# Weight passes, bias casts, key copies and diagonals of the first rounds of a gated cross-attention block put at other places in the engines' lists

## Chip, cores and metric

The kernel runs on one core of one Trainium2 chip. The metric is device time in microseconds (us). Clock figures are those that the profile shows for TensorE: 1.00 is 2.4 GHz, 0.5 is 1.2 GHz.

## What is computed

Inputs are `x` (2 x 1024 rows of 256), a context of 2 x 154 rows of 256, a weight tensor `fside` (2 x 8 heads x 1024 x 154), gates, and the weights of a feed-forward part.

```
q  = layernorm(x);  scores = q . ctx   (8 heads of 32, 154 keys)
p  = softmax(scores) * (rank of fside within its row < 32);  p = p / (sum p + 1e-5)
x1 = x + tanh(g_xattn) * (layernorm(p . ctx) * gamma + beta)
h  = bit_linear(layernorm(x1), w1)            # rows rounded to 127 steps, w1 to -1, 0, 1
h  = silu(depthwise_conv3(h) + conv_b)
out = x1 + tanh(g_ffn) * bit_linear(h, w2)
```

## The kernel before

The 2048 rows are 16 tiles of 128 rows. There is no scheduler: each engine has a list written out by hand, a function `one(i, u)` called for rounds i = -1 to 15 (unrolled), then `drain`. A round is a software pipeline: on VectorE (DVE) it finds the 32 largest of tile i, on ScalarE (ACT) it does the exponentials of tile i, while attention of tile t = i-1, the taps of tile y = i-3 and the second product of tile s = i-4 pass through TensorE (PE), ACT and GpSimd (POOL). Engines meet only by semaphores, and each engine goes through its list in order, so an instruction that waits holds all that stands behind it on that engine.

DVE has the most work. Four times for each of 8 heads it takes the 8 largest (`largest`, MAX8, L1207) and strikes them out (`knock_out`, L1213). Between these stand `row_max` (L1197, the negated row maxima that the exponentials need), `inverse` (L1248, `rden`, the first step after attention), `result_stats` (L1221, the statistics of x1), `widest_in` (L1296, the maximum of xn) and `inverse_in` (L1308). The loop that ties a round together is this: `widest_in` and `inverse_in` on DVE release the rounding of xn on ACT (L985), its turn and the first product on PE, the masks (L915), `copy_h` (L1043), the exponentials (L927) and the copies of the turned exponentials `copy_exT` (L934) on ACT; POOL multiplies mask and exponentials in `keep_top` (L441, L443), PE turns them (`exT_turn`, L635), makes the second four heads' scores (`scores`, L616) and attention (`attend`, L642, L646); then DVE has `rden`; POOL makes the scales (L415 to L422) and x1 (`add_attention`, L474, L477), and DVE the statistics.

The first rounds also carry work that is done once. For w1 (k = 0) and w2 (k = 1): `weights_abs` (L869), `weights_sum` (L591, PE), `weights` and `gate_scale` (L1178 to L1190, DVE), `weights_ratio` (L875), `weights_round` (L880), `weights_sign` (L886), `weights_turn` (L602, 16 turns on PE) and `weights_copy` (L895, L898). For the second batch's keys: `keys_turn` (L578) and `copy_keys` (L860, 8 copies). For the convolution's bias, held as three bf16 rows: `bias_cast` (L906, ACT) and `bias_rest` (L522, POOL), each needing the one before; `diagonals` (L511, POOL) makes the taps' weights, and `values` (L507) copies the context. The taps are `convolve` (L678, L680), in two halves of four chunks.

Of the kernel before, what the change touches and what calls it, by code (L numbers as in the profile page):

```python
# [34 lines left out]
def gated_block(nc, x, ctx_in, fside, g_xattn, g_ffn, gamma, beta, w1, conv_w, conv_b, w2, out):  # L35
# [19 lines left out]
    with ExitStack() as stack:  # L55
# [111 lines left out]
        def key_bank(n):  # L167
            return [ps_m[:, :], ps_o[:, :], ps_a[:, 0], ps_a[:, 1]][n]

# [211 lines left out]
        def _(pool):  # L381
# [142 lines left out]
            def one(i, u):  # L524
                v, t, s, f = 1 - u, i - 1, i - 2, i + 1
                if live(t):
                    keep_top(t, v)
                if live(s):
                    rescale_hid(s)
                if live(i - LAG_OUT - 1):  # L530
                    add_output(i - LAG_OUT - 1, v)
                if live(f):
                    mean_root(f)
                if i in (1, 2):
                    bias_rest(i - 1)
# [11 lines left out]
                if i == 1:  # L547
                    values(1)
                if live(t):
                    make_rstd(t, 1)  # L550
                    make_shift(t, 1)
                    add_attention(t)
                if live(f) and i > 0:
                    add_beta(f)
                if live(t):
                    make_rstd(t, 2)
                    make_shift(t, 2)
                    scale_diagonal(t)

            def drain():  # L560
# [11 lines left out]
        def _(pe):  # L572
# [14 lines left out]
            def weights_sum(k):  # L587
                pe.wait_ge(wabs_done, k + 1)
                if k:
                    pe.wait_ge(o_used, 1)  # L590
                pe.matmul(ps_o[:, k:k + 1], ones[:], wabs[:, k:k + 1], start=True, stop=True).then_inc(wsum_done, 1)  # L591

            def weights_turn(k):

                pe.wait_ge(wtern_done, k + 1)
                pe.wait_ge(pool_const, CONSTS)
                pe.wait_ge(exp_done, H)
                if k:
                    pe.wait_ge(kT_copied, HG * B * G)
                for n in range(2):  # L600
                    for m in range(8):
                        pe.transpose(ps_a[:, n, :].bitcast(BF16)[:, m * P:m * P + P],  # L602
                                     wtern[:, k, (8 * n + m) * P:(8 * n + m + 1) * P], ident_bf[:]
                                     ).then_inc(wT_done, 1)
# [57 lines left out]
            def convolve(s, chunks=range(HC)):  # L662
# [65 lines left out]
            def first_product(t):  # L728
# [31 lines left out]
            def attention(t, v, i=None):  # L760
                exT_turn(t, v, 0)
                if i is not None and live(i):
                    scores(i, 1)
# [15 lines left out]
            def one(i, u):  # L779
# [5 lines left out]
                if live(t):  # L785
                    attention(t, v, i)
                if i == 1:
                    weights_turn(0)
                if live(y):
                    convolve(y, range(HALF))  # L790
                if live(s):
                    turn_z(s)
                if live(f):
                    turn_q(f)
                    if not live(s):
                        scores(f, 0)
# [12 lines left out]
                if i == 1:  # L809
                    weights_sum(1)  # L810
                    pe.wait_ge(wT_copied, 2)
                    keys_turn(2)
                    keys_turn(3)
                if i == 2:
                    weights_turn(1)

# [32 lines left out]
        def _(act):  # L849
# [4 lines left out]
            def copy_keys(n):  # L854

                if n == 0:
                    act.wait_ge(kbd_zero, 1)
                act.wait_ge(kT_done, n + 1)
                for j in range(HG):
# [29 lines left out]
            def weights_copy(k):  # L889
                for n in range(2):  # L890
                    act.wait_ge(wT_done, 16 * k + 8 * n + 8)
                    blocks = ps_a[:, n, :].bitcast(BF16)
                    if k == 0:
# [157 lines left out]
            def one(i, u):  # L1051
# [27 lines left out]
                if live(t):  # L1079
                    mask(t, v, 1)  # L1080
                if live(t - 1):
                    copy_h(t - 1)
# [5 lines left out]
                if live(s):  # L1088
                    half_tanh(s)
                if i == 1:  # L1090
                    weights_sign(0)
                if i == 2:
                    weights_ratio(1)
# [5 lines left out]
                if i == 2:  # L1099
                    weights_round(1)  # L1100
                    copy_keys(2)
                    copy_keys(3)
                if live(s):
# [4 lines left out]
                if later:  # L1108
                    front_variance(f)
                if i == 1:  # L1110
                    weights_copy(0)
                if later:
                    front_norm(f)
# [15 lines left out]
                if live(t):  # L1129
                    quantise_x(t)  # L1130
                    copy_xiT(t)
                if i == 2:
                    weights_copy(1)
                if i == NT - 1:
                    half_tanh(y)
                    copy_y(y)
                if i in (0, 1, 2):
                    bias_cast(i)

# [27 lines left out]
        def _(dve):  # L1167
# [176 lines left out]
            def one(i, u):  # L1344
# [36 lines left out]
                if i == 2:  # L1381
                    weights(1)
                    gate_scale(1)
                knock_out(1, u, range(H))
# [26 lines left out]
                knock_out(3, u, range(2, 3))  # L1411
                a = scales_in(t, a)
                knock_out(3, u, range(3, 4))
                inverse_in(a)
                knock_out(3, u, range(4, 8))

# [97 lines left out]
```

## Time and profile before

| what | us |
|---|---|
| median of 3 runs (lowest, highest) | 417.27 (414.54, 420.84) |
| the profiled execution, its own time | 417.18 |
| its span, first to last instruction | 415.4 |
| DVE busy in the span | 356.9 |

The profiled execution lasts 1.78 us longer than its span. A row of the timeline gives the start, the length, engine, line, operation, what is written from what, a count, and in brackets how long the engine had been idle and what ended that. Rows on PE are modelled at their ends.

### The profile page before, as it was taken

The page shows a single profiled execution, that of the slowest core. Times are in us where ns is not written, and L with a number is a line of the kernel's source. Part 1 is how long each engine was busy: PE and PEld are TensorE (multiplying, and loading weights), DVE is VectorE, ACT ScalarE, POOL GpSimd, SP SyncE. Part 2 cuts the span into 40 slices and gives each one's busy share as a digit, 9 for nine tenths or more (in the row PEclk, how much of TensorE's full clock was granted, in tenths as well). Part 3 has the DMA queues.
Part 4 walks back from the last instruction along what each step waited for, and adds up shares of the span by engine and source line. Part 5 has one row for each costly group of instructions (what it writes and reads, how often), then busy time and mean ns, then how long its engine had stood idle before and what let it go on. Part 6 is the DMA issues. An engine that isn't in the chain of part 4 may idle for free. (4 is left out here: it accounts for less than half of the span.)

```text
span 415.4 us, 8099 instructions
## 1 busy us (share of the span) xinstructions
PE 303.2 (73%) x2228; PEld 256.7 (62%) x2228; DVE 356.9 (86%) x1838; ACT 272.2 (66%) x630; POOL 228.1 (55%) x376
## 2 busy tenths in 40 slices
PE   1547580559796969697978878787969696958794
PEld 0336360439684858586767767585858494938783
DVE  6995764837999999999989899999999999974674
ACT  4886675374668677766858595868686867572234
POOL 7427455353665757565756667676767665615100
PEclk9965565555999999989898999899999989995999
DMA  7491100200202020200102020202020200000001
GB/s 214 97 310 32 43 20 0 57 6 1 62 2 62 2 76 2 70 6 14 62 2 73 2 74 3 75 1 75 1 76 0 76 15 2 14 0 0 15 14 38
DMA packets 26760, 17.56 MB, mean 42 GB/s; under 512 B 3621, under 2 KB 26713, under 8 KB 26716
## 3 DMA queue, kind: packets, MB, share of 16 engines
q1 hardware_dynamic: 26716, 17.05, 15.1%
q8 instruction: 18, 0.29, 0.3%
q14 instruction: 26, 0.21, 0.2%
HBM read 14.95 MB, written 2.10 MB: 41 GB/s over the span
## 5 line engine op out<-in xcount | busy, mean ns | idle before, releaser
L1213 DVE MATCH_REPLACE8 wk<-top,wk 128x154 f32<-128x154 f32 x384 | 112.6, 304 | 0.0
L1207 DVE MAX8 top<-wk 128x8 f32<-128x154 f32 x384 | 93.0, 301 | 0.0
L680 PE MATMUL ps_a<-hid,diag 128*128 128x128 f32 x648 | 90.8, 291 | 0.0
L680 PEld LDWEIGHTS ps_a<-hid,diag 128*128 128x128 f32 x648 | 84.3, 198 | 1.4 <-issue 0.2
L616 PE MATMUL ps_s<-kbd,qT 128*128 128x308 f32 x124 | 49.9, 535 | 24.6 <-ACT ex L927 18.1
L616 PEld LDWEIGHTS ps_s<-kbd,qT 128*128 128x128 f32 x124 | 25.3, 226 | 36.6 <-ACT ex L927 22.6
L927 ACT ACTIVATE ex<-ps_s,negmax 128x154 f32<-128x154 f32 x124 | 46.6, 400 | 0.0
L467 POOL TENSOR_TENSOR z<-th,yrow 128x1024 f32<-128x1024 f32 x13 | 30.7, 2363 | 23.5 <-ACT th L1008 23.5
L646 PEld LDWEIGHTS ps_o<-vmain,exT 128*128 128x128 f32 x256 | 38.3, 228 | 0.0
L646 PE MATMUL ps_o<-vmain,exT 128*128 128x33 f32 x256 | 37.5, 296 | 0.0
L1213 DVE MATCH_REPLACE8 wk<-top,wt 128x154 f32<-128x154 f32 x128 | 37.1, 303 | 0.0
L635 PE MATMUL ps_b<-ident,ex 128*128 128x128 f32 x124 | 24.0, 328 | 17.5 <-POOL ex L443 17.4
L451 POOL TENSOR_TENSOR hid<-hraw,dqrow 128x1024 f32<-128x1024 f32 x15 | 35.5, 2369 | 0.7 <-ACT dqrow L1049 0.7
L441 POOL TENSOR_TENSOR ex_rem<-ex,keep 128x104 f32<-128x104 f32 x30 | 11.7, 390 | 43.6 <-ACT keep L915 40.0
L443 POOL TENSOR_TENSOR ex<-ex,keep 128x512 f32<-128x512 f32 x30 | 34.9, 1165 | 0.0
L635 PEld LDWEIGHTS ps_b<-ident,ex 128*128 128x128 f32 x124 | 18.2, 171 | 25.2 <-issue 23.7
L1207 DVE MAX8 top<-wt 128x8 f32<-128x154 f32 x128 | 29.7, 304 | 3.9 <-DMA wt<-in_fside_Bx8xSxS_dram 3.8
L1197 DVE TENSOR_REDUCE negmax<-ps_s 128x4 f32<-128x616 f32 x31 | 24.5, 792 | 9.2 <-PE ps_s L616 7.9
L934 ACT ACTIVATE exT<-ps_b 128x640 f32<-128x640 f32 x31 | 22.3, 718 | 14.3 <-PE ps_b L636 14.2
L1213 DVE MATCH_VALUE_LOAD wk<-top,wk 128x8 f32 x384 | 30.7, 80 | 0.0
L417 POOL TENSOR_TENSOR rstd<-vareps,mhalf_col 128x1 f32<-128x1 f32 x48 | 26.5, 552 | 3.8
L709 PE MATMUL ps_o<-w2T,ziT 128*128 128x256 bf16 x128 | 16.7, 274 | 15.6 <-ACT ziT L978 15.6
(171 smaller groups left out, 702.5 us busy)
## 6 DMA issues: line engine op xcount, KB each, us to landing
wt<-in_fside_Bx8xSxS_dram SPq DMA_DIRECT2D x15, 616.0 KB, 4.5
out_dram<-res SPq DMA_DIRECT2D x16, 128.0 KB, 4.4
xs<-in_x_dram SPq DMA_DIRECT2D x1, 1536.0 KB, 9.6
hid<-in_L_ffn_w_dram SPq DMA_DIRECT2D x1, 1024.0 KB, 6.9
hid<-in_L_ffn_w_dram SPq DMA_DIRECT2D x2, 512.0 KB, 4.9
wt<-in_fside_Bx8xSxS_dram SPq DMA_DIRECT2D x2, 308.0 KB, 3.5
xs<-in_x_dram SPq DMA_DIRECT2D x2, 128.0 KB, 3.3
ctx_main<-in_ctx_dram SPq DMA_DIRECT2D x2, 128.0 KB
```

Source lines behind the costliest of these rows:

```text
L417: pool.tensor_tensor(rstd[:, k:k + 1], vareps[:, k:k + 1], mhalf_col[:], ALU.pow).then_inc(rstd_done[k], 1)
L443: pool.tensor_tensor(ex[:, v, heads, 0:P], ex[:, v, heads, 0:P], keep[:, heads, 0:P], ALU.mult).then_inc(keep_done, 1)
L451: pool.tensor_tensor(hid[:, :, ds(col, P)], hraw[:], dqrow[:].unsqueeze(1).to_broadcast([P, HC, P]), ALU.mult).then_inc(hid_done, 1)
L467: pool.tensor_tensor(z[:], th[:], yrow[:], ALU.mult).then_inc(z_done, 1)
L616: mm = pe.matmul(score_ps(t, g)[:, n, 0:2 * S2], qT[:, g], kb[:, n * 2 * S2:(n + 1) * 2 * S2], start=True, stop=True)
L635: pe.transpose(exT_ps(t, g)[:, j], ex[:, v, HG * g + j, 0:P], ident[:])
L646: mm = pe.matmul(o_ps[:, h], exT[:, g, j], vmain[:, ds(batch(t), 1), h].rearrange("p a d -> p (a d)"), start=False, stop=(j == HG - 1))
L680: mm = pe.matmul(y_ps(s)[:, c], diag[:, c, k], hid[:, c, ds(col + k, P)], start=False, stop=(k == 2))
L927: act.activation(ex[:, u, h, 0:S2], score_ps(t, g)[:, j // 2, S2 * (j % 2):S2 * (j % 2) + S2], ACT.Exp, bias=negmax[:, u, h:h + 1], accum_ ...
L1197: dve.tensor_reduce(negmax[:, u, HG * g:HG * g + HG].rearrange("p (a h) -> p a h", a=2), sc, AX, ALU.max, negate=True).then_inc(max_done, 1)
L1207: found[h] = step(dve.max(top8[:, h], src[:, u, h]))
L1213: ins = dve.match_replace(wk[:, u, h], top8[:, h], src[:, u, h], KNOCKED)
```

## The change

Nothing is added or taken away; instructions stand at other places. On ACT: the first bias cast goes from the end of round 0 to that of round 1, the second from round 1 to round 2, the third into round 3 between the two `copy_exT`; w1's sign pass goes ahead of the first exponentials of round 1; w2's absolute values go ahead of w1's copy; w2's ratio and rounding go from between the copies of round 2 to behind `copy_qT`, its sign and copy to round 3; the key copies go from round 2 to the end of round 1. On PE: the turns of w1 go to between the two `exT_turn` of round 1, those of w2 from the end of round 2 into round 3 behind the first half of the taps and into `ps_b`, the key turns to behind `turn_q` of round 1. On POOL: `bias_rest` and `values(1)` go to the end of their rounds. On DVE, in every round: three of the last MAX8 go ahead of x1's statistics, and one knock-out more ahead of xn's maximum; in round 2 w2's scale goes from behind the second `row_max` to behind the first MAX8s.

```diff
         def key_bank(n):
-            return [ps_m[:, :], ps_o[:, :], ps_a[:, 0], ps_a[:, 1]][n]
+            return [ps_m[:, :], ps_o[:, :], ps_o[:, 0:S2], ps_o[:, S2:2 * S2]][n]
...
             def weights_turn(k):
+                pair = [ps_a, ps_b][k]
...
                 if k:
-                    pe.wait_ge(kT_copied, HG * B * G)
+                    pe.wait_ge(exT_copied, 6)
...
                     pe.wait_ge(cb_cast, 3)
-                    pe.wait_ge(wT_copied, 4)
+                    pe.wait_ge(wT_copied, 2)
...
                 if first(t):
                     pe.wait_ge(wT_copied, 2)
+                elif t == 2:
+                    pe.wait_ge(wT_copied, 4)
...
                 if i == 1:
-                    weights_abs(1)
+                    copy_keys(2)
+                    copy_keys(3)
                 if i == 2:
-                    weights_sign(1)
+                    weights_ratio(1)
+                    weights_round(1)
+                if i == 3:
+                    weights_copy(1)
...
                 largest(0, u, range(H))
+                if i == 2:
+                    weights(1)
+                    gate_scale(1)
                 knock_out(0, u, range(H))
...
                 knock_out(2, u, range(6, 8))
+                largest(3, u, range(0, 3))
                 a = result_stats(t)
-                largest(3, u, range(0, 1))
+                largest(3, u, range(3, 4))
                 spread(2, a)
-                largest(3, u, range(1, 8))
-                knock_out(3, u, range(0, 2))
+                largest(3, u, range(4, 8))
+                knock_out(3, u, range(0, 3))
                 a = widest_in(t)
```

Where the lists now differ, at three places. In the changed kernel a line's number is up to 7 higher than before (PE by 1 to 4, ACT by 5, DVE by 6).

ACT in round 2, before, from the first `copy_exT` on (`exT`); `hid` is where w2 is staged, `kbd` the keys, `scratch` the variance of the next tile, `qn` and `qT` its query, `att` the attention row:

```order
L934 ACTIVATE exT<-ps_b 128x640
L875 ACTIVATE hid<-hid,wscale 128x8x256
L934 ACTIVATE exT<-ps_b 128x640
L948 ACTIVATE xrow,xsum<-xs 128x256
L880 ACTIVATE hid<-hid 128x8x256
L860 ACTIVATE kbd<-ps_a 32x154 x8
L927 ACTIVATE ex,ex_rem<-ps_s,negmax 128x154 x4
L953 ACTIVATE scratch,var<-xrow,nmean_root 128x256
L960 ACTIVATE qn<-xrow,nshift,rstd 128x256
L1014 ACTIVATE att<-att,mshift,rstd 128x256
L972 ACTIVATE qT<-ps_m 128x256
L886 ACTIVATE wtern<-hid 128x2048
```

The same stretch of ACT in the changed kernel:

```order
L939 ACTIVATE exT<-ps_b 128x640 x2
L953 ACTIVATE xrow,xsum<-xs 128x256
L932 ACTIVATE ex,ex_rem<-ps_s,negmax 128x154 x4
L958 ACTIVATE scratch,var<-xrow,nmean_root 128x256
L965 ACTIVATE qn<-xrow,nshift,rstd 128x256
L1019 ACTIVATE att<-att,mshift,rstd 128x256
L977 ACTIVATE qT<-ps_m 128x256
L880 ACTIVATE hid<-hid,wscale 128x8x256
L885 ACTIVATE hid<-hid 128x8x256
L1027 ACTIVATE xn<-xs,mshift,rstd 128x256
```

Two passes over w2 and eight key copies no longer stand between the copies of the turned exponentials and the variance; the two passes now stand ahead of xn.

POOL in round 1, before, from the mean of the next tile on (`cbrow` is the bias row, `diag` the taps' diagonals, `vmain` the values):

```order
L427 TENSOR_TENSOR nmean<-xsum,mean_col 128x1
L429 TENSOR_TENSOR nmean_root<-nmean,root_col 128x1
L522 TENSOR_TENSOR cbrow<-cbrow,cbias 97x1024
L415 TENSOR_TENSOR vareps<-var,eps_col 128x1
L417 TENSOR_TENSOR rstd<-vareps,mhalf_col 128x1
L433 TENSOR_TENSOR nshift<-nmean,rstd 128x1
L511 TENSOR_TENSOR diag<-ident,cw 128x1536
L507 COPY vmain<-ctx_main 128x8x32
```

POOL in the changed kernel at the end of round 1 and the start of round 2 (`ex_rem` and `ex` are `keep_top`):

```order
L422 TENSOR_SCALAR mshift<-mv,rstd 128x1
L492 TENSOR_TENSOR dqdiag<-ident,dq 128x128
L522 TENSOR_TENSOR cbrow<-cbrow,cbias 97x1024
L507 COPY vmain<-ctx_main 128x8x32
L441 TENSOR_TENSOR ex_rem<-ex,keep 128x4x26
L443 TENSOR_TENSOR ex<-ex,keep 128x4x128
```

The subtraction on the bias row and the value copy no longer stand ahead of x1 of the same round, but right ahead of the next round's `keep_top`; the subtraction stands there at the end of round 2 too.

PE in round 3, before, at the end of the first half of the taps (`ps_a<-hid,diag`):

```order
L678 MATMUL ps_a<-ones_row,cbias 128x128
L680 MATMUL ps_a<-hid,diag 128x128 x3
L659 MATMUL ps_m<-ident,qn 128x128 x2
L616 MATMUL ps_s<-kbd,qT 128x308 x2
L678 MATMUL ps_a<-ones_row,cbias 128x128
```

The same place in the changed kernel:

```order
L680 MATMUL ps_a<-ones_row,cbias 128x128
L682 MATMUL ps_a<-hid,diag 128x128 x3
L604 MATMUL ps_b<-ident_bf,wtern 128x128 x16
L661 MATMUL ps_m<-ident,qn 128x128 x2
L618 MATMUL ps_s<-kbd,qT 128x308 x2
```

The 16 turns of w2 now stand ahead of the turn of the next tile's query; on ACT the copy of that query (`copy_qT`) and then w2's copy stand ahead of xn.

## Rows read from the trace of the kernel before

**Rows 1.** The page, part 2: granted PE clock in 40 slices of 10.4 us.
```profile
PEclk9965565555999999989898999899999989995999
```
**Rows 2.** Timeline of DVE, rounds 1 to 3.
```profile
31.43 0.80 DVE L1197 TENSOR_REDUCE negmax<-ps_s 128x4 f32<-128x616 f32 x1 [0.17 <-PE ps_s L616]
36.63 0.21 DVE L1248 RECIPROCAL rden<-ps_o 128x8 f32<-128x8 f32 x1 [4.40 <-PE ps_o L646]
...
43.74 0.43 DVE L1221 BATCH_NORM_STATS2 stats<-xs 128x6 f32<-128x256 f32 x1 [2.16 <-POOL xs L477]
...
46.48 0.41 DVE L1296 TENSOR_REDUCE amax<-xn 128x1 f32<-128x256 f32 x1
...
48.95 0.80 DVE L1197 TENSOR_REDUCE negmax<-ps_s 128x4 f32<-128x616 f32 x1
...
74.48 0.43 DVE L1221 BATCH_NORM_STATS2 stats<-xs 128x6 f32<-128x256 f32 x1 [7.29 <-POOL xs L477]
...
79.69 0.80 DVE L1197 TENSOR_REDUCE negmax<-ps_s 128x4 f32<-128x616 f32 x1
...
92.85 0.80 DVE L1197 TENSOR_REDUCE negmax<-ps_s 128x4 f32<-128x616 f32 x1 [6.54 <-PE ps_s L616]
98.05 0.21 DVE L1248 RECIPROCAL rden<-ps_o 128x8 f32<-128x8 f32 x1 [2.10 <-PE ps_o L646]
...
103.84 0.43 DVE L1221 BATCH_NORM_STATS2 stats<-xs 128x6 f32<-128x256 f32 x1 [0.83 <-POOL xs L477]
...
109.04 0.80 DVE L1197 TENSOR_REDUCE negmax<-ps_s 128x4 f32<-128x616 f32 x1
```
**Rows 3.** Timeline of ACT, rounds 1 to 3.
```profile
32.50 0.70 ACT L934 ACTIVATE exT<-ps_b 128x640 f32<-128x640 f32 x1 [0.37 <-PE ps_b L636]
...
34.95 0.52 ACT L953 ACTIVATE scratch<-xrow,nmean_root 128x256 f32<-128x256 f32 x1
...
45.77 0.60 ACT L1022 ACTIVATE xn<-xs,mshift,rstd 128x256 f32<-128x256 f32 x1 [1.50 <-POOL mshift L422]
...
49.16 1.05 ACT L906 ACTIVATE cbias<-cbrow 33x1024 bf16<-33x1024 f32 x1
...
57.91 2.01 ACT L875 ACTIVATE hid<-hid,wscale 128x2048 f32<-128x2048 f32 x1 [2.89 <-DVE wscale L1181]
...
66.59 0.51 ACT L953 ACTIVATE scratch<-xrow,nmean_root 128x256 f32<-128x256 f32 x1
...
83.24 1.94 ACT L898 ACTIVATE w2T<-ps_a 128x1024 bf16<-128x1024 bf16 x2 [3.37 <-PE ps_a L602]
```
**Rows 4.** Timeline of POOL, rounds 1 to 3.
```profile
34.08 2.12 POOL L522 TENSOR_TENSOR cbrow<-cbrow,cbias 97x1024 f32<-97x1024 f32 x1
...
37.22 2.75 POOL L511 TENSOR_TENSOR diag<-ident,cw 128x1536 f32<-128x1536 f32 x1
...
68.31 2.75 POOL L511 TENSOR_TENSOR diag<-ident,cw 128x1536 f32<-128x1536 f32 x1
...
87.23 0.39 POOL L441 TENSOR_TENSOR ex_rem<-ex,keep 128x104 f32<-128x104 f32 x1 [8.64 <-ACT keep L915]
```
**Rows 5.** Timeline of PE: turns of w1, first taps, next turn of a query.
```profile
36.41 1.90 PE L602 MATMUL ps_a<-ident_bf,wtern 128*128 128x128 bf16 x16
...
97.83 0.29 PE L678 MATMUL ps_a<-ones_row,cbias 97*128 97x128 bf16 x1
...
103.08 0.38 PE L659 MATMUL ps_m<-ident,qn 128*128 128x128 f32 x2
```
**Rows 6.** The page, part 5: the two operations of the search.
```profile
L1213 DVE MATCH_REPLACE8 wk<-top,wk 128x154 f32<-128x154 f32 x384 | 112.6, 304 | 0.0
L1207 DVE MAX8 top<-wk 128x8 f32<-128x154 f32 x384 | 93.0, 301 | 0.0
```
**Rows 7.** A full round in windows: busy PE, PEld, DVE, ACT, POOL, clock, DMA.
```profile
109.00:130.30 21.30, 16.85 (x140) 14.49 (x140) 21.08 (x113) 15.91 (x40) 13.46 (x21) 1.00 0.12 31
```
**Rows 8.** Who DVE waited for from 109 us on: total, times, longest.
```profile
DVE stats L1221 <- POOL xs L477: 3.2, 5, 0.7
```

More of the change, by code:

```diff
@@ L533, in one @@
                     mean_root(f)
-                if i in (1, 2):
-                    bias_rest(i - 1)
                 if live(i - LAG_OUT):
@@ L546, in one @@
                     parameters()
-                if i == 1:
-                    values(1)
                 if live(t):
@@ L558, in one @@
                     scale_diagonal(t)
+                if i in (1, 2):
+                    bias_rest(i - 1)
+                if i == 1:
+                    values(1)
             def drain():
@@ L590, in weights_sum @@
                     pe.wait_ge(o_used, 1)
+                    pe.wait_ge(kT_copied, HG * B * G)
                 pe.matmul(ps_o[:, k:k + 1], ones[:], wabs[:, k:k + 1], start=True, stop=True).then_inc(wsum_done, 1)
             def weights_turn(k):
+                pair = [ps_a, ps_b][k]
                 pe.wait_ge(wtern_done, k + 1)
@@ L598, in weights_turn @@
                 if k:
-                    pe.wait_ge(kT_copied, HG * B * G)
+                    pe.wait_ge(exT_copied, 6)
                 for n in range(2):
                     for m in range(8):
-                        pe.transpose(ps_a[:, n, :].bitcast(BF16)[:, m * P:m * P + P],
+                        pe.transpose(pair[:, n, :].bitcast(BF16)[:, m * P:m * P + P],
                                      wtern[:, k, (8 * n + m) * P:(8 * n + m + 1) * P], ident_bf[:]
@@ L761, in attention @@
                 exT_turn(t, v, 0)
+                if t == 0:
+                    weights_turn(0)
                 if i is not None and live(i):
@@ L786, in one @@
                     attention(t, v, i)
-                if i == 1:
-                    weights_turn(0)
                 if live(y):
                     convolve(y, range(HALF))
+                if i == 3:
+                    weights_turn(1)
                 if live(s):
@@ L794, in one @@
                     turn_q(f)
+                    if i == 1:
+                        pe.wait_ge(o_used, 1)
+                        keys_turn(2)
+                        keys_turn(3)
                     if not live(s):
@@ L810, in one @@
                     weights_sum(1)
[L811 to L815, printed above, removed]
             def drain():
@@ L857, in copy_keys @@
                     act.wait_ge(kbd_zero, 1)
-                act.wait_ge(kT_done, n + 1)
+                act.wait_ge(kT_done, n + 1 if n < G else B * G)
                 for j in range(HG):
@@ L891, in weights_copy @@
                     act.wait_ge(wT_done, 16 * k + 8 * n + 8)
-                    blocks = ps_a[:, n, :].bitcast(BF16)
+                    blocks = [ps_a, ps_b][k][:, n, :].bitcast(BF16)
                     if k == 0:
@@ L1080, in one @@
                     mask(t, v, 1)
+                if i == 1:
+                    weights_sign(0)
                 if live(t - 1):
@@ L1089, in one @@
                     half_tanh(s)
[L1090 to L1093, printed above, removed]
+                if i == 3:
+                    bias_cast(2)
                 if live(t):
@@ L1098, in one @@
                     front_sum(f)
[L1099 to L1102, printed above, removed]
                 if live(s):
@@ L1110, in one @@
                 if i == 1:
+                    weights_abs(1)
                     weights_copy(0)
+                if i == 3:
+                    weights_sign(1)
                 if later:
@@ L1118, in one @@
                 if i == 1:
-                    weights_abs(1)
+                    copy_keys(2)
+                    copy_keys(3)
                 if i == 2:
-                    weights_sign(1)
+                    weights_ratio(1)
+                    weights_round(1)
+                if i == 3:
+                    weights_copy(1)
                 if live(s):
@@ L1131, in one @@
                     copy_xiT(t)
-                if i == 2:
-                    weights_copy(1)
                 if i == NT - 1:
@@ L1136, in one @@
                     copy_y(y)
-                if i in (0, 1, 2):
-                    bias_cast(i)
+                if i in (1, 2):
+                    bias_cast(i - 1)
             def drain():
@@ L1380, in one @@
                     row_max(i, u, 1)
-                if i == 2:
-                    weights(1)
-                    gate_scale(1)
                 knock_out(1, u, range(H))
@@ L1404, in one @@
                 knock_out(2, u, range(6, 8))
+                largest(3, u, range(0, 3))
                 a = result_stats(t)
-                largest(3, u, range(0, 1))
+                largest(3, u, range(3, 4))
                 spread(2, a)
-                largest(3, u, range(1, 8))
-                knock_out(3, u, range(0, 2))
+                largest(3, u, range(4, 8))
+                knock_out(3, u, range(0, 3))
                 a = widest_in(t)
-                knock_out(3, u, range(2, 3))
+                knock_out(3, u, range(3, 4))
                 a = scales_in(t, a)
-                knock_out(3, u, range(3, 4))
+                knock_out(3, u, range(4, 5))
                 inverse_in(a)
-                knock_out(3, u, range(4, 8))
+                knock_out(3, u, range(5, 8))
             def keep_top(t, v, g):
```

## The prediction

> **What bounds the kernel now.** I read the page first, then DVE's timeline for the idle time in brackets, then ACT, POOL and PE around each of those waits, and last one full round in windows. From 109 us on a round lasts 21.3 us, and DVE is busy for 21.08 of them [rows 7]: there the search for the 32 largest sets the pace, and only 3.2 us are lost in five waits for x1 [rows 8]. In rounds 1 to 3 it is otherwise. DVE stands idle 4.40 us ahead of `rden` and 2.16 ahead of x1's statistics in round 1, 7.29 ahead of the statistics in round 2, 6.54 ahead of the second row maximum, 2.10 ahead of `rden` and 0.83 ahead of the statistics in round 3 [rows 2]. These six make 23.3 us, and no engine is full there: PE, ACT and POOL wait for each other in a chain, with one-time work standing in the lists between two links. The page also shows PE's clock at half speed for most of that stretch and near full speed from slice 11 (104 us) on [rows 1].
>
> The example with the longest wait: in round 2 ACT sat idle 2.89 us for w2's scale ahead of its ratio pass of 2.01 us, which stood between the two copies of the turned exponentials; the rounding pass and eight key copies followed, so that the variance of the next tile came only at 66.59 [rows 3]. POOL takes that variance first, then the diagonals, then the scale for x1, and x1's statistics started at 74.48, 7.89 us after the variance [rows 2, 3]. So every us by which the variance comes earlier is a us for DVE. The change takes nothing away; the sum is about where its links now stand.
>
> **Round 1.** The first bias cast no longer holds the mask at the round's start, and the turns of w1 go ahead of the second scores instead of behind attention. DVE reached the second row maximum at 31.43 less 0.17 = 31.26, and that maximum (0.80) now comes last ahead of the four exponentials and the variance. Before, from 31.43 to the variance at 34.95 were 3.52 us, with the copy at 32.50 waiting for PE [rows 2, 3]. If copy and row sum are done by the time of the maximum, about 1.3 of these go (an estimate) and the variance starts at 33.5; if not, at 34.8. I take 33.5. The bias subtraction of 2.12 us also leaves the path between the variance and x1 [rows 4]. With 7.89 behind it the statistics come at 41.4 (bound 42.7) instead of 43.74. That `rden` comes earlier than 36.63 buys nothing further: the 4.40 wait there shrinks, and the wait for x1, behind the diagonals, grows from 2.16 to some 3. xn ended 45.77 + 0.60 - 43.74 = 2.63 after the statistics began, so its maximum starts at 44.0. From the maximum to the next round were 48.95 - 46.48 = 2.47; one knock-out of 112.6/384 = 0.29 now stands ahead of it, which leaves 2.18 [rows 2, 3, 6]. Round 2 starts at 46.2 instead of 48.95: a gain of 2.75 (bound 1.45).
>
> **Round 2.** What is new on the path: the first bias cast stands at the end of round 1 on ACT, and POOL has the subtraction and the value copy ahead of `keep_top`. Before, the cast started 49.16 - 46.48 = 2.68 after xn's maximum and took 1.05 [rows 2, 3]: now 46.7 to 47.75. The subtraction of 2.12 ends at 49.9 and the value copy, a quarter of its columns, is put at 0.5: `keep_top` at 50.35. From there to the second row maximum were 92.85 - 87.23 = 5.62 in round 3 [rows 2, 4]; about 0.3 of it was PE waiting for exponentials, which are now done earlier than `keep_top` (an estimate): 5.3, so 55.65. w2's scale, moved ahead of the first knock-outs, will wait for w2's sum on PE, some 0.7 us by my count, but DVE would have to wait for the scores anyway: nothing, as long as the scores come last; 0.7 if they don't. Row maximum to variance 3.52, variance to statistics 7.89: 67.05 instead of 74.48. Ahead of xn ACT now has two passes of about 2.0 each [rows 3]. They start when the query is copied, more than 1 us ahead of the statistics, so that they end between 0 and 2.0 after xn could have begun; I take 0.5. xn's maximum at 67.05 + 2.63 + 0.5 = 70.2, round 3 at 72.3 instead of 79.69: gain so far 7.4.
>
> **Round 3.** Again cast (72.9 to 73.9), subtraction to 76.0, `keep_top`; the masks no longer wait for w2's copy, which came at 83.24 after 3.37 us of waiting [rows 3]. Second row maximum at 76.0 + 5.3 = 81.3. `rden` 98.05 - 92.85 = 5.20 later, at 86.5, and the statistics 103.84 - 98.05 = 5.79 after that, at 92.3 [rows 2]; the third bias cast and w2's sign lie in ACT's waits. Now the new link: xn stands behind `copy_qT` and w2's copy, and these behind the taps and the turns of w2. The taps' first half started 0.22 ahead of `rden` and lasted 103.08 - 97.83 = 5.25 to the next turn [rows 2, 5], three chunks at half clock and the last at full clock. At the same rate it runs from 86.3 to 91.55. The 16 turns took 1.90 at half clock [rows 5], half of that at full clock; then query turn 0.4, its copy 0.4, w2's copy 1.94, xn 0.60 [rows 3, 5]: 95.8. Without it xn would end at 92.3 + 2.63 = 94.9. The end of PE's half clock decides: at half clock throughout it costs about 2.0 more, at full clock from the start the 0.9 goes. Round 4 starts at 95.85 + 2.18 = 98.0 instead of 109.04: the gain is 11.0.
>
> **Later rounds.** Three MAX8 (93.0/384 = 0.24 each [rows 6]) now stand ahead of the statistics and one knock-out more ahead of xn's maximum. Where DVE waited for x1, the MAX8s fill the wait: at most the 3.2 us [rows 8]. Where x1 was there in time, the statistics come 0.73 later and xn's maximum 0.73 + 2.63 against 46.48 - 43.74 = 2.74 before [rows 2, 3], less the knock-out of 0.29: 0.33 a round, at most 4.0 in twelve. I take 0 between these. No DMA is moved past a wait; SP's list is unchanged.
>
> Sum: 417.18 - 11.0 = **406.2 us**. The profiled execution (span and 1.78 around it) is 0.09 off the median of the runs, so I leave that.
>
> **A rule weighed.** The subtractions move from stretches in which DVE was idle to stretches in which it works. The diagonals took 2.75 us beside a working DVE at 37.22 and 2.75 beside an idle one at 68.31 [rows 2, 4], so I charge nothing for sharing. The Trainium skill ("GPSIMD Engine Reference", section 8, Key points) says that GpSimd shares its SBUF interfaces with VectorE and that they collide where VectorE's instructions have two SBUF inputs or run in a two-port mode. By the rows the sum stays 406.2; by that rule in its widest reading, every POOL pass beside DVE slowed, it is the case of rival 3.
>
> **Rivals.**
> 1. PE's clock rises before the taps, in the stretch from `keep_top` to attention. For it: the page's slices 3 and 6 show more than half speed [rows 1]. Against: at the same place in round 3 it stayed at half speed. Each of rounds 2 and 3 then gains about 1 to 1.5 us on scores and turns, and xn's 0.9 goes: 406.2 - 3.4 = 402.8.
> 2. The later rounds pay: x1 is mostly in time and the 0.33 falls due in all twelve: 410.2. For it: only five waits for x1 in those rounds [rows 8].
> 3. POOL becomes the bound: the subtractions right ahead of `keep_top` take twice 2.12 in both rounds, or the casts ahead of them come that much later, 2.1 each: 406.2 + 4.2 = 410.4. The equal 2.75s speak against it. By the skill's rule above this is what would happen; the rows don't bear it out.
> 4. The slower side: PE keeps half clock beyond round 3. In a full round it is busy 16.85 us at full clock [rows 7]; at half clock twice that, 33.7, so PE would set a round of 33.7 instead of 21.3: 12.4 more. From the first such round on the gain of 11.0 is used up; two give 406.2 + 24.8 = 431. For it: PE had half clock for most of the first 100 us, whole attention phases among them [rows 1]. Against: the taps brought full clock back within their first half.
>
> **How the numbers follow.** My forecast 60%, rivals 15, 13, 8 and 4%. The forecast's own range, from its bounds (1.3 in round 1, 2.0 each in rounds 2 and 3 upward; 3 us of regained waits downward): 402 to 410. With rivals 1 to 3 and a part of the regained waits beside rival 1, the range is 400.5 to 412. Two per cent, about what a measurement of this kernel can tell from no change, lies at 408.8. Faster: 0.53 of the forecast's 0.60, 0.15, 0.05 of rival 2, 0.02 of rival 3, so 0.75. Same: 0.07, 0.08 and 0.06, 0.21. Slower: 0.04.
>
> **What would show it.** Right: negmax rows that open rounds 2, 3 and 4 at about 46, 72 and 98 us; the long wait for x1 in round 2 below 2 us, but one of about 3 in round 1; bias subtractions right ahead of `keep_top`; xn in round 3 right behind w2's copy; a full round of 21.3. Wrong in a step: round 2's variance later than 60 us, PE at 0.5 in a full round, or waits ahead of xn's maximum in most later rounds. The prediction as a whole is wrong if round 4 opens after 104 us or later rounds last over 21.7.

## The result, and the profile after

The changed kernel takes 403.05 us (median of 4 runs, 402.21 to 404.5) against 416.61 for the kernel before in the same comparison (414.54 to 420.84). The ratio is 0.9694 with a 95% interval of 0.9637 to 0.9752: 3% faster. In a second comparison (run after2) it was 0.9711 (0.9668 to 0.9753). The ratios leave out executions in a slower state (over 1.5% above the fastest of the same kernel), so that they are not the quotients of the medians beside them. The forecast was 406.2, with 400.5 to 412 as the range.

The profiled execution took 402.21 us with a span of 400.4, 15.0 less than before; the medians lie 13.6 apart, so this pair of executions shows a little more than the usual gain. The page's line of granted PE clock, slices of 10.0 us, to hold against [rows 1]:

```profile
PEclk9997565599999989898999989999989999976999
```

In the first rounds a clock near half now shows in slices 5 to 8 (40 to 80 us); before it began with slice 3, at 21 us, and lasted to 104 us. Both lines also fall in slice 37, near the end.

DVE's timeline of the changed kernel, rounds 1 to 3 and the opening of round 4, the rows that answer to [rows 2]:

```profile
31.16 0.80 DVE L1203 TENSOR_REDUCE negmax<-ps_s 128x4 f32<-128x616 f32 x1
32.91 0.21 DVE L1254 RECIPROCAL rden<-ps_o 128x8 f32<-128x8 f32 x1 [0.95 <-PE ps_o L648]
...
41.36 0.43 DVE L1227 BATCH_NORM_STATS2 stats<-xs 128x6 f32<-128x256 f32 x1 [2.83 <-POOL xs L477]
...
44.02 0.42 DVE L1302 TENSOR_REDUCE amax<-xn 128x1 f32<-128x256 f32 x1 [0.21 <-ACT xn L1027]
...
46.21 0.80 DVE L1203 TENSOR_REDUCE negmax<-ps_s 128x4 f32<-128x616 f32 x1
...
55.12 0.80 DVE L1203 TENSOR_REDUCE negmax<-ps_s 128x4 f32<-128x616 f32 x1 [1.17 <-PE ps_s L618]
58.25 0.21 DVE L1254 RECIPROCAL rden<-ps_o 128x8 f32<-128x8 f32 x1
...
66.44 0.43 DVE L1227 BATCH_NORM_STATS2 stats<-xs 128x6 f32<-128x256 f32 x1 [2.58 <-POOL xs L477]
...
69.44 0.42 DVE L1302 TENSOR_REDUCE amax<-xn 128x1 f32<-128x256 f32 x1 [0.55 <-ACT xn L1027]
...
71.63 0.80 DVE L1203 TENSOR_REDUCE negmax<-ps_s 128x4 f32<-128x616 f32 x1
...
80.12 0.80 DVE L1203 TENSOR_REDUCE negmax<-ps_s 128x4 f32<-128x616 f32 x1 [1.86 <-PE ps_s L618]
83.13 0.20 DVE L1254 RECIPROCAL rden<-ps_o 128x8 f32<-128x8 f32 x1
...
88.90 0.43 DVE L1227 BATCH_NORM_STATS2 stats<-xs 128x6 f32<-128x256 f32 x1 [0.15 <-POOL xs L477]
91.55 0.42 DVE L1302 TENSOR_REDUCE amax<-xn 128x1 f32<-128x256 f32 x1 [0.20 <-ACT xn L1027]
93.74 0.80 DVE L1203 TENSOR_REDUCE negmax<-ps_s 128x4 f32<-128x616 f32 x1
```

Rounds 2, 3 and 4 open 2.74, 8.06 and 15.30 us earlier than before. The end of the span is 15.0 earlier: all of the gain lies ahead of round 4, and behind it no more than 0.3 us is lost on balance. Of the six large waits of [rows 2], 0.95, 2.83, 2.58 and 1.86 are left of the first four (the second has grown), nothing of the fifth, and 0.15 of the last. Two more waits of the kernel before, in its round 2, stand behind the dots of [rows 2]:

```profile
56.81 0.80 DVE L1197 TENSOR_REDUCE negmax<-ps_s 128x4 f32<-128x616 f32 x1 [1.23 <-PE ps_s L616]
62.25 0.21 DVE L1248 RECIPROCAL rden<-ps_o 128x8 f32<-128x8 f32 x1 [1.96 <-PE ps_o L646]
```

The wait at the second row maximum of round 2 is therefore not new (1.17 now); that at `rden` is gone.

ACT and POOL of the changed kernel, in two fences, the steps that were moved:

```profile
46.58 1.05 ACT L911 ACTIVATE cbias<-cbrow 97x1024 bf16<-97x1024 f32 x1
...
64.97 2.00 ACT L880 ACTIVATE hid<-hid,wscale 128x2048 f32<-128x2048 f32 x1
67.00 1.92 ACT L885 ACTIVATE hid<-hid 128x2048 f32<-128x2048 f32 x1
68.82 0.58 ACT L1027 ACTIVATE xn<-xs,mshift,rstd 128x256 f32<-128x256 f32 x1
...
87.43 1.93 ACT L903 ACTIVATE w2T<-ps_b 128x1024 bf16<-128x1024 bf16 x2
90.92 0.60 ACT L1027 ACTIVATE xn<-xs,mshift,rstd 128x256 f32<-128x256 f32 x1 [1.57 <-POOL mshift L422]
```

```profile
35.19 2.75 POOL L511 TENSOR_TENSOR diag<-ident,cw 128x1536 f32<-128x1536 f32 x1
...
47.70 2.12 POOL L522 TENSOR_TENSOR cbrow<-cbrow,cbias 97x1024 f32<-97x1024 f32 x1 [2.31 <-ACT cbias L911]
...
50.12 0.39 POOL L441 TENSOR_TENSOR ex_rem<-ex,keep 128x104 f32<-128x104 f32 x1
...
75.34 0.39 POOL L441 TENSOR_TENSOR ex_rem<-ex,keep 128x104 f32<-128x104 f32 x1
```

In round 2 xn stands right behind w2's rounding pass, with no wait of its own: that pass is what xn waited for. In round 3 it is not w2's copy, which had ended at 89.36, but POOL's scale. The rounds behind round 3 in windows, with the columns of [rows 7]; each window runs from one maximum of xn to the next:

```profile
112.82:134.10 21.28, 16.83 (x142) 14.46 (x141) 20.98 (x113) 15.87 (x38) 14.11 (x22) 1.00 0.13 31
134.10:156.53 22.43, 18.13 (x143) 15.67 (x141) 21.25 (x113) 15.84 (x38) 14.11 (x22) 0.92 0.14 35
```

### The profile page after: what moved, and what is told of

Its sections match the earlier page's. It is cut to its first block and busy times, and to the rows that moved or that the text cites. A ratio compares the mean times of both kernels' runs of the same rounds, so it can differ in the third digit from the quotient of the medians.

```text
span 400.4 us, 8099 instructions
## 1 busy us (share of the span) xinstructions
PE 292.5 (73%) x2228; PEld 247.6 (62%) x2228; DVE 356.6 (89%) x1838; ACT 272.3 (68%) x630; POOL 227.7 (57%) x376
## 5 line engine op out<-in xcount | busy, mean ns | idle before, releaser
L1213 DVE MAX8 top<-wk 128x8 f32<-128x154 f32 x384 | 94.5, 303 | 0.0
L682 PE MATMUL ps_a<-hid,diag 128*128 128x128 f32 x648 | 87.2, 283 | 0.0
L682 PEld LDWEIGHTS ps_a<-hid,diag 128*128 128x128 f32 x648 | 81.0, 192 | 1.2 <-issue 0.2
L618 PE MATMUL ps_s<-kbd,qT 128*128 128x308 f32 x124 | 48.9, 527 | 18.9 <-ACT ex L932 14.2
L648 PEld LDWEIGHTS ps_o<-vmain,exT 128*128 128x128 f32 x256 | 34.6, 210 | 0.0
L939 ACT ACTIVATE exT<-ps_b 128x640 f32<-128x640 f32 x31 | 22.2, 717 | 17.6 <-PE ps_b L638 17.6
L648 PE MATMUL ps_o<-vmain,exT 128*128 128x33 f32 x256 | 34.1, 280 | 0.0
```

The source lines that it names most:

```text
L618: mm = pe.matmul(score_ps(t, g)[:, n, 0:2 * S2], qT[:, g], kb[:, n * 2 * S2:(n + 1) * 2 * S2], start=True, stop=True)
L648: mm = pe.matmul(o_ps[:, h], exT[:, g, j], vmain[:, ds(batch(t), 1), h].rearrange("p a d -> p (a d)"), start=False, stop=(j == HG - 1))
L682: mm = pe.matmul(y_ps(s)[:, c], diag[:, c, k], hid[:, c, ds(col + k, P)], start=False, stop=(k == 2))
L1213: found[h] = step(dve.max(top8[:, h], src[:, u, h]))
```

## The experiments

Each kernel is the changed one with one edit; its times stand against the kernel before, run beside it in the same comparison. Single executions of one kernel differ by up to 13 us (415.85 to 429.2 for the kernel before in one comparison). In time none of the four kernels that undo a step (u_dve, u_pass, u_keys, u_bias) can be told from the changed kernel: their ratios, 0.9664 to 0.9669, are no higher than its 0.9694, with intervals of 0.007 to 0.011 to either side. What a step is worth is therefore read from rounds 1 to 3 of one trace each. As a measure of chance there: two executions of the changed kernel itself opened round 3 at 71.63 and 71.15.

**DVE's order of before (u_dve).**

```diff
-                largest(3, u, range(0, 3))
                 a = result_stats(t)
-                largest(3, u, range(3, 4))
+                largest(3, u, range(0, 1))
                 spread(2, a)
-                largest(3, u, range(4, 8))
-                knock_out(3, u, range(0, 3))
+                largest(3, u, range(1, 8))
+                knock_out(3, u, range(0, 2))
...
```

> The changed kernel with DVE's order of before in every round: x1's statistics ahead of all eight last MAX8, xn's maximum one knock-out earlier. Theory (a wash in the later rounds): the waits ahead of xn's maximum, 3.4 us in 12 later rounds, fall below 1 us, and about 3 us of waits for x1 come back; in rounds 1 and 2, where DVE waits for x1 anyway, three MAX8 less fill the wait, about 0.4 us each. Time 403 to 405 us. Rival (the later rounds pay for the move): the 3.4 us go and nothing comes back, time 399.5 to 400.5.

Measured 404.84 us, ratio 0.9664 (0.9592 to 0.9736). Who DVE waited for from 93.7 to 378 us, in total, times and longest, first in the changed kernel, then here:

```profile
DVE amax L1302 <- ACT xn L1027: 3.4, 12, 0.4
```

```profile
DVE stats L1227 <- POOL xs L477: 4.6, 7, 0.7
```

Round 3 opened at 71.56, and rounds without a dip of the clock lasted 21.25 us against 21.28. One order waits for x1, the other for xn; the order of the MAX8s is worth nothing that shows.

**w2's passes back between the copies of round 2 (u_pass).**

```diff
+                if i == 2:
+                    weights_ratio(1)
                 if live(t):
                     copy_exT(t, 1)
                 if later:
                     front_waits(f)
                     front_sum(f)
+                if i == 2:
+                    weights_round(1)
...
-                if i == 2:
-                    weights_ratio(1)
-                    weights_round(1)
                 if i == 3:
                     weights_copy(1)
```

> The changed kernel with w2's ratio and rounding passes back between the copies of the turned exponentials of round 2, as before; all else as changed. Theory (the chain variance to x1 sets round 2): the ratio pass falls into ACT's wait of 2.33 us ahead of the second copy and costs nothing, since w2's scale is now there early; the rounding pass of 1.9 us stands ahead of the variance, so x1's statistics of round 2 come 1.9 us later (68.3 instead of 66.4), and the wait ahead of xn's maximum (0.55) shrinks to about 0.2: time 404 to 405. Rival (DVE's idle time in round 2 came from the late scale, not from the passes): no difference, 403.

Measured 405.52 us, 0.9664 (0.9584 to 0.9743). ACT in round 2 and DVE's statistics behind it:

```profile
56.88 1.91 ACT L885 ACTIVATE hid<-hid 128x2048 f32<-128x2048 f32 x1
...
60.14 0.52 ACT L958 ACTIVATE scratch<-xrow,nmean_root 128x256 f32<-128x256 f32 x1
```

```profile
68.03 0.43 DVE L1228 BATCH_NORM_STATS2 stats<-xs 128x6 f32<-128x256 f32 x1 [4.26 <-POOL xs L477]
```

The rounding pass holds the variance, the statistics come 1.6 later (66.44 to 68.03). xn, no longer behind the two passes, gives 0.34 of it back (70.69 - 68.03 = 2.66 against 3.00), and round 3 opens 1.25 later, at 72.88. This execution, of 410.78 us, is a long one by two later rounds of 26.15 and 25.34; up to the second row maximum of round 2 it runs as the changed kernel's (55.15 against 55.12).

**Key turns and copies back to round 2 (u_keys).**

```diff
         def key_bank(n):
-            return [ps_m[:, :], ps_o[:, :], ps_o[:, 0:S2], ps_o[:, S2:2 * S2]][n]
+            return [ps_m[:, :], ps_o[:, :], ps_a[:, 0], ps_a[:, 1]][n]
...
-                    if i == 1:
-                        pe.wait_ge(o_used, 1)
-                        keys_turn(2)
-                        keys_turn(3)
...
                     weights_sum(1)
+                    pe.wait_ge(wT_copied, 2)
+                    keys_turn(2)
+                    keys_turn(3)
...
+                if i == 2:
+                    copy_keys(2)
+                    copy_keys(3)
...
-                if i == 1:
-                    copy_keys(2)
-                    copy_keys(3)
```

> The changed kernel with the second batch's key turns at the end of round 1 on PE and the eight key copies in round 2 ahead of the second exponentials on ACT, as before. Theory: the copies of 2.5 us stand ahead of the variance of round 2, x1's statistics come 2.5 us later (68.9 instead of 66.4), time 405.0 to 406. Rival (the copies hide in ACT's idle time, of which there are 7 us in that round): no difference, 403.

Measured 406.62 us, 0.9669 (0.9572 to 0.9767). The copies took 2.47 at 56.40 on ACT, ahead of the variance; the statistics of round 2 came at 68.26 (1.8 later, where 2.5 was expected), and round 3 opened at 73.45, 1.8 later too. Its span was the changed kernel's 400.4 all the same, since its later rounds lost less to a lower clock (4 long ones of 12, not 5; the last section has more on them).

**Casts, subtractions and the value copy at their old places (u_bias).**

```diff
                 if live(f):
                     mean_root(f)
+                if i in (1, 2):
+                    bias_rest(i - 1)
...
+                if i == 1:
+                    values(1)
...
-                if i in (1, 2):
-                    bias_rest(i - 1)
-                if i == 1:
-                    values(1)
...
-                if i == 3:
-                    bias_cast(2)
...
-                if i in (1, 2):
-                    bias_cast(i - 1)
+                if i in (0, 1, 2):
+                    bias_cast(i)
```

> The changed kernel with bias casts (ends of rounds 0, 1 and 2), subtractions (ahead of the next tile's rstd) and the value copy at their places of before. Theory: round 1 loses, for the mask waits again for the first cast and w1's sign pass then stands behind it, and subtraction and value copy lie between variance and x1: statistics at 44 to 46 instead of 41.4, so 3 to 4 us later. Rounds 2 and 3 win, for the subtraction no longer stands ahead of keep_top: 1 to 2 us each. Time 402 to 405. Rival (the bias move is what gains): 407 or more, as the loss of round 1 stays and nothing comes back.

Measured 408.54 us, 0.9665 (0.9559 to 0.9771). The first cast on ACT, here and in the kernel before, then DVE's timeline of u_bias, rounds 1 to 3:

```profile
27.63 1.06 ACT L911 ACTIVATE cbias<-cbrow 97x1024 bf16<-97x1024 f32 x1 [3.20 <-DMA cbrow<-in_L_ffn_conv_b_dram]
```

```profile
26.49 1.06 ACT L906 ACTIVATE cbias<-cbrow 97x1024 bf16<-97x1024 f32 x1 [2.04 <-DMA cbrow<-in_L_ffn_conv_b_dram]
```

```profile
35.06 0.80 DVE L1201 TENSOR_REDUCE negmax<-ps_s 128x4 f32<-128x616 f32 x1 [3.82 <-PE ps_s L618]
...
46.84 0.43 DVE L1225 BATCH_NORM_STATS2 stats<-xs 128x6 f32<-128x256 f32 x1 [3.46 <-POOL xs L477]
...
71.78 0.43 DVE L1225 BATCH_NORM_STATS2 stats<-xs 128x6 f32<-128x256 f32 x1 [2.54 <-POOL xs L477]
...
96.66 0.42 DVE L1300 TENSOR_REDUCE amax<-xn 128x1 f32<-128x256 f32 x1 [0.20 <-ACT xn L1027]
```

The loss in round 1 is 5.5 (41.36 to 46.84); 5.3 of it are there at the statistics of round 2 and 5.1 at xn in round 3. It is the largest loss of the four, and little of it comes back; the 1 to 2 us expected back in each of rounds 2 and 3 are not there. The statistics of round 1 come later than even in the kernel before (43.74): the cast, which waited 3.20 for its DMA, holds the masks behind it, as it did there, and now w1's sign pass of 1.90 too, which the change put ahead of the exponentials. So not all of the 5.5 is the bias move by itself: the transfer let the cast begin 1.14 later than in the kernel before (27.63 against 26.49), and 1.90 is the sign pass at its new place. That leaves 2.4, as much as round 1 gained by the whole change (43.74 to 41.36). Undoing one step at a time makes round 3 open later by -0.07, 1.25, 1.82 and 5.33, together 8.3, and the whole change moved it by 8.06; with 1.14 of a late transfer in the sum, that the two are so near is in part chance. The moves of w1's turns and sign were not undone by themselves, so what they are worth isn't shown.

**The diagonals in POOL's idle time (diag).** They still stood between the variance and x1.

```diff
                     keep_top(t, v)
+                if i == 1:
+                    diagonals(1)
...
-                if i in (1, 2):
-                    diagonals(i - 1)
...
                     parameters()
+                    diagonals(0)
```

> The changed kernel with the two diagonal passes of 2.75 us on POOL moved out of the path between variance and x1: the first behind the parameters of round 0 (POOL idle 3.6 us there), the second behind keep_top of round 1 (idle 5.2 us). Theory (these passes are what x1 waits for now): statistics of round 1 about 1 us earlier (ACT's copy of w1 then comes last), of round 2 about 2.6 us more; time 399 to 400. Rival (x1 waits for ACT's variance alone, and another wait takes the place): within 1 us of 403.

Measured 403.18 us, 0.9621 (0.9565 to 0.9676): in time the rival's case. DVE in round 2, from an execution of 406.91 us:

```profile
59.61 0.21 DVE L1255 RECIPROCAL rden<-ps_o 128x8 f32<-128x8 f32 x1 [2.10 <-PE ps_o L649]
...
65.40 0.43 DVE L1228 BATCH_NORM_STATS2 stats<-xs 128x6 f32<-128x256 f32 x1 [0.17 <-POOL xs L477]
```

The wait for x1 is gone (2.58 to 0.17), and one for attention has come (0 to 2.10): round 3 opens only 1.05 earlier, 0.7 of it from round 1. This execution had half clock in round 2's attention (1.75 us for eight products against 0.98 in the changed kernel's), twice (1.75 - 0.98) = 1.5 of the new wait; at full clock round 3 would have opened 2.6 earlier (an estimate from these rows).

**The bias chain in the idle time (free).** Each cast goes between the two copies of the turned exponentials of its round, in rounds 1 to 3, each subtraction (rounds 1 and 2) and the value copy on POOL ahead of the next tile's mean.

```diff
+                if i == 1:
+                    values(1)
+                if i in (1, 2):
+                    bias_rest(i - 1)
                 if live(f):
                     mean_root(f)
...
-                if i in (1, 2):
-                    bias_rest(i - 1)
-                if i == 1:
-                    values(1)
...
-                if i == 3:
-                    bias_cast(2)
+                if i in (1, 2, 3):
+                    bias_cast(i - 1)
...
-                if i in (1, 2):
-                    bias_cast(i - 1)
```

> The changed kernel with the bias chain put into idle stretches: each cast on ACT between the two copies of the turned exponentials of rounds 1, 2 and 3, each subtraction on POOL ahead of the next tile's mean, the value copy there in round 1. Theory (cast and subtraction ahead of keep_top cost rounds 2 and 3): keep_top of round 2 starts at about 47.6 instead of 50.1, the waits for the scores of 1.17 and 1.86 us go; time 400 to 401. Rival (w2's sum and the clock hold the scores): 402 to 403.

Measured 402.23 us, 0.9573 (0.9513 to 0.9632), a median within the rival's 402 to 403. Round 1 was at half clock in this execution (`rden` waited 2.50), so round 2 opened 1.4 later. From there to xn's maximum of round 3 it took 43.5 us (47.65 to 91.16) against 45.3: the second row maximum of round 2 (55.30) no longer waits for PE, and that of round 3 waits 1.01 instead of 1.86.

**Both (best2), and both with DVE's old order (best_dve), beside the changed kernel (after2).** The edits are those of diag and free together; best_dve adds that of u_dve.

> The changed kernel once more, unaltered, beside best2 and best_dve on one chip. If single executions vary only by the clock of rounds 1 to 3 (rden's wait of round 1 was 0.95 us at full clock and about 2.5 at half), its median stays at 0.964 to 0.975 of the kernel before, and its profile shows the statistics of round 2 between 66 and 68 us and round 3 opening between 71.5 and 73. Rival: the gain hangs on the chip; then the ratio moves by over 0.01.

> Diagonals and bias chain both in POOL's and ACT's idle stretches, again, now in the same call as the changed kernel. Theory (the two moves shorten the chain of rounds 1 to 3): 3 to 5 us below after2, since round 3 of the first such run had xn's maximum at 86.90 against 91.55; opening of round 3 again near 67 us. Rival (the earlier difference was that of two calls and of a lucky clock): within 1.5 us of after2.

> As best2, with DVE's order of MAX8, statistics and knock-outs of the kernel before. Theory (DVE's order is a wash in the later rounds, since a wait for x1 or one for xn of 0.2 to 0.7 us a round is there in either order): within 1 us of best2; per round the waits at the statistics come back (4 to 5 us in all from 100 us on) and those at xn's maximum go. Rival (x1 is now in time, so the MAX8s ahead only delay it): 2 to 4 us faster than best2.

Against the same runs of the kernel before (419.95 us), on one chip: the changed kernel (after2) 405.74 us, 0.9711 (0.9668 to 0.9753); best2 397.67, 0.951 (0.9471 to 0.955); best_dve 400.27, 0.9544 (0.9484 to 0.9604). The program of best2 had been run before in another comparison (best): 400.22 us and 0.9534 (0.9475 to 0.9594), where 396 to 398 had been expected if the two gains add up and 399 to 400 if both moves remove the same wait. best2 beats the kernel before, and the changed one by 8.1 us, where 3 to 5 were expected. after2's ratio came as expected; its statistics of round 2 (65.98) and its opening of round 3 (71.15) lie just below the ranges named. DVE's timeline of best2 in rounds 2 and 3:

```profile
45.52 0.80 DVE L1202 TENSOR_REDUCE negmax<-ps_s 128x4 f32<-128x616 f32 x1
...
53.17 0.79 DVE L1202 TENSOR_REDUCE negmax<-ps_s 128x4 f32<-128x616 f32 x1
56.93 0.21 DVE L1253 RECIPROCAL rden<-ps_o 128x8 f32<-128x8 f32 x1 [0.68 <-PE ps_o L649]
...
62.72 0.43 DVE L1226 BATCH_NORM_STATS2 stats<-xs 128x6 f32<-128x256 f32 x1 [0.17 <-POOL xs L477]
...
67.90 0.80 DVE L1202 TENSOR_REDUCE negmax<-ps_s 128x4 f32<-128x616 f32 x1
...
86.98 0.42 DVE L1301 TENSOR_REDUCE amax<-xn 128x1 f32<-128x256 f32 x1 [0.21 <-ACT xn L1028]
```

Round 2 lasts 22.4 us (21.6 in best's trace) against 25.4: it is nearly a round of the steady kind. In the traces diag alone took 1.05 off the opening of round 3, free alone 1.0 off the length of round 2, and both together 3.7 to 4.5. With the 1.5 that half clock cost diag's execution put back, the two alone add up to 3.6, so that by the traces they gain side by side, diag at the wait for x1 and free at the second row maximum; best's time, at the other expectation, has one later round of 26.18 in its trace. xn's maximum of round 3 is 5.2 earlier than in after2's trace (92.2), and of the 6.4 between the two spans the other 1.2 is one later round fewer under a low clock (7, not 8). best_dve stands as far as its interval reaches with best2 (86.9 for that maximum, 21.25 a steady round): the expected 2 to 4 us of the rival are not there.

**PE made busy ahead of the first turns of rounds 2 and 3 (fill).** Eight products whose results nobody reads; nothing else is changed.

```diff
+            def filler():
+                pe.wait_ge(wT_copied, 2)
+                for _ in range(8):
+                    pe.transpose(ps_a[:, 0, 0:P], ident[:], ident[:])
...
             def attention(t, v, i=None):
+                if t in (1, 2):
+                    filler()
```

> The changed kernel with eight extra turns of the identity on PE (into a bank free there, results unused) ahead of the first turns of rounds 2 and 3, where PE stands idle about 2.4 us. Theory (PE's clock sets the second scores there): the granted clock in those rounds rises earlier, the waits for scores of 1.17 and 1.86 us shrink by half or more, time 401 to 402, and its runs lie closer together. Rival (the clock is not what holds the scores): 403, or up to 0.5 more for the extra work.

Measured 403.47 us, 0.9635 (0.9586 to 0.9683). PE in round 3 behind the filler:

```profile
78.01 0.63 PE L637 MATMUL ps_b<-ident,ex 128*128 128x128 f32 x4 [0.82 <-issue]
...
78.58 1.20 PE L618 MATMUL ps_s<-kbd,qT 128*128 128x308 f32 x4
```

First turns and scores ran at full clock here, at 0.63 and 1.20 against 1.09 and 2.04 in the changed kernel, and round 3's wait at the second row maximum fell from 1.86 to 0.52. In ten other traces of the changed kernel and its variants the same first turns took 1.08 or 1.09, so this is not likely a matter of one execution. In round 2 it did nothing (1.18 against 1.17), and the time is the rival's 403: from the opening of round 3 to xn's maximum were 18.6 us instead of 19.9, but the round behind it had half clock at its first turns (1.08 at 96.91) and lasted 23.0 instead of 21.3.

## Why the prediction was right, and where it was off

- **Round 1** came out step by step (what was predicted stands in brackets): statistics 41.36 (41.4), xn's maximum 44.02 (44.0), round 2 at 46.21 (46.2), with the wait at `rden` shrunk to 0.95 and that for x1 grown to 2.83, as worked out. The u_bias run shows that without the bias move nothing of this gain is there; how much of it needs the new places of w1's passes too was not tested apart.
- **Round 2**: `keep_top` 50.12 (50.35), second row maximum 55.12 (55.65), statistics 66.44 (67.05). w2's scale made DVE wait for its sum, 0.64 us at its longest, and it cost nothing, since the row maximum behind it still waited 1.17 for the scores. The two passes ahead of xn were put at 0.5 and cost 0.37 (69.44 - 66.44 - 2.63). The wait for x1, put below 2 us, was 2.58: attention ended early, so that DVE came to the statistics sooner. That was the wrong sign to look at; the start of the statistics was right. The prediction's list of six waits also leaves out the 1.23 and 1.96 of round 2 shown above; its sum doesn't use the list.
- **Round 3** is where the sum was off. It opened at 71.63 (72.3), and round 4 at 93.74 instead of 98.0. Of these 4.26, 0.67 are from round 2; from `keep_top` to the second row maximum were 4.78, not 5.3; from there to `rden` 3.01, not the 5.20 taken from before; and the 0.9 for xn behind w2's copy was not there. The step that failed was to carry half clock over to attention and the taps: 2.19 of the 4.26 lie between the second row maximum and `rden`, 0.9 at xn. PE's timeline of the changed kernel there, first turns, second scores, second turns, attention, a chunk of the taps, w2's turns:

```profile
76.95 1.09 PE L637 MATMUL ps_b<-ident,ex 128*128 128x128 f32 x4 [2.37 <-POOL ex L443]
...
78.04 2.04 PE L618 MATMUL ps_s<-kbd,qT 128*128 128x308 f32 x4
79.92 0.60 PE L637 MATMUL ps_b<-ident,ex 128*128 128x128 f32 x4
...
80.69 0.97 PE L648 MATMUL ps_o<-vmain,exT 128*128 128x33 f32 x8
...
82.68 0.88 PE L682 MATMUL ps_a<-hid,diag 128*128 128x128 f32 x6
...
85.75 1.06 PE L604 MATMUL ps_b<-ident_bf,wtern 128*128 128x128 bf16 x16
```

The same attention products in the kernel before:

```profile
94.12 1.75 PE L646 MATMUL ps_o<-vmain,exT 128*128 128x33 f32 x8
```

Full clock came between the first and the second turns (0.60 against 1.09 for the same work), ahead of attention and taps, so that w2's turns ended at 86.8 and its copy 1.57 us ahead of xn's scale. That is rival 1, put at 402.8 with 15%: its mechanism was right and its sum near (3.4 worked out, 3.6 by these rows), but the sum was met in part by luck: nearly all of it fell in round 3 and not in rounds 2 and 3 alike, and at attention more than at the scores, which still took 2.04 (2.42 before, 1.30 a round later at full clock). The profiled execution ended at 402.21, and the median at 403.05 lies 3.2 below the forecast. In after2's execution the clock rose a little later, within attention: `rden` waited 0.75, and from the opening of round 3 to xn's maximum were 21.0 us instead of 19.9, so that 1.1 of the 4.26 hangs on the execution. Why it rises before the taps now and didn't in the kernel before was not settled; fill shows only that more work on PE ahead of the turns brings it earlier in round 3.
- **Later rounds** were put at 0, and are: 21.28 us from one maximum of xn to the next in a round at full clock, 21.23 to 21.27 before, with five longer rounds in either trace. The wait moved from the statistics [rows 8] to xn's maximum, 0.20 in a steady round: 12 waits, 3.4 us in all. The prediction named such waits as a sign of a wrong step; they came, and cost nothing, since the 3.2 at the statistics went. Its signs of round 4 at 98 us and of xn right behind w2's copy did not come. Rival 2's 0.33 a round is refuted by u_dve.
- **Rival 3** fell: the subtraction took 2.12 beside a working DVE, as before, and the cast began 2.56 behind xn's maximum (2.68 in the estimate). The prediction took it that the subtractions of before ran beside an idle DVE; the second (61.39 to 63.52) did so only until 62.25, which changes no term. **Rival 4** fell with the clock at 1.00 in the full rounds and 0.92 in a longer one.

## What to carry to other kernels

Where engines wait for each other in a ring, follow one wait back to the first instruction that could have started earlier, and count which one-time work stands between two links. Putting that work into a stretch in which its engine is idle gains as long as the next link is not late for a reason of its own. best2 went on where the change had left two such links, and gained 8 us more. A duration taken from a stretch at half clock is a bound and not a value, once the change moves the work around it.

## What was not expected of the hardware

In the two traced executions of the changed kernel the difference comes mostly from the later rounds, not from the stretch that the change touches (there, half clock in round 1 cost 1.4 in two executions, those of free and fill). Of the twelve rounds between the maxima of xn from round 3 on, the changed kernel's profiled execution had 7 of 21.3 us and 5 of 22.2 to 22.7; after2's, the same program, had 4 and 8. In the windows above the short kind shows a clock of 1.00 and PE busy for 16.83 us, the long kind 0.92 and 18.13, while ACT and POOL are alike. One such round costs 0.9 to 1.5 us, and three more of them, with the 0.6 by which xn's maximum of round 3 came later, make about the 4.0 between the two spans. The kernel before had 5 of them. Three traces (best, diag, u_pass) have rounds of 25.3 to 26.2 us as well, with PE busy for 21.6 to 23.0 us at a clock of 0.80 and 0.74; one such round costs 4 to 5 us, more than most steps of the change. What lowers the clock in a round in which PE does the same work was not found.
